# Scores in pairs, full units of the row maximum, and one ring of seven PSUM banks in a transformer block

**Trace summary.** The page is one execution under the profiler, slowest core; times in us unless marked ns, Lnnn a source line. Parts: engine busy times, 40 slices in busy tenths (PEclk is TensorE's granted clock), DMA queues, the critical chain, the costliest instruction groups (busy, mean ns, idle before and its releaser), DMA issues.

```text
span 778.7 us, 12573 instructions
## 1 busy us (share of the span) xinstructions
PE 748.2 (96%) x4792; PEld 539.2 (69%) x4792; DVE 447.8 (58%) x617; ACT 357.3 (46%) x701; POOL 40.7 (5%) x73
## 2 busy tenths in 40 slices
PE   4999999999999987999999999998899999999998
PEld 3788887888888754555655555554488788888886
DVE  4734366544777568877677777760177543453443
ACT  3433224434166600566677676677624333333331
POOL 4100010000212120000000000000021000000000
PEclk9999999999999995899999999999999999999999
DMA  8222622222015572450441514001002223223241
GB/s 306 85 81 90 274 82 82 94 108 81 1 54 203 196 188 35 87 93 9 87 72 24 94 27 68 5 5 43 1 2 81 82 85 117 82 85 118 81 135 54
DMA packets 23870, 67.99 MB, mean 87 GB/s; under 512 B 3060, under 2 KB 12148, under 8 KB 23364
## 3 DMA queue, kind: packets, MB, share of 16 engines
q1 hardware_dynamic: 23824, 67.36, 29.9%
HBM read 56.60 MB, written 12.06 MB: 88 GB/s over the span
## 4 chain that ended last, share of the span: by engine, by line
PE 91%; DVE 4%; ACT 3%; DMA 1%; issue 1%; SPq 0%; ACTq 0%; DVEq 0%
PE ring_ps L546 13%; PE ring_ps L548 13%; PE ring_ps L547 12%; PE bank L736 9%; PE bank L721 9%; PE bank L546 7%; PE bank L547 7%; PE bank L548 7%; PE ring_ps L674 6%; PE bank L725 3%; DVE maxp L1125 3%; PE ring_ps L681 2%; ACT probs L914 1%; PE ring_ps L696 1%; PE bank L652 1%; DMA raw<-w_ffn 1%
## 5 line engine op out<-in xcount | busy, mean ns | idle before, releaser
L914 ACT ACTIVATE probs<-bank 128x512 f32<-128x512 f32 (+3 forms) x366 | 160.3, 496 | 114.9 <-PE bank L725 90.8
L1125 DVE TENSOR_REDUCE maxp<-ring_ps 128x2 f32<-128x1024 f32 (+4 forms) x153 | 171.1, 1158 | 53.8 <-PE ring_ps L681 28.0
L546 PE MATMUL ring_ps<-xnT_hi,gu_hi 128*128 128x512 f32 x352 | 140.0, 398 | 3.0 <-DVE xnT_lo L963 2.7
L548 PE MATMUL ring_ps<-xnT_hi,gu_lo 128*128 128x512 f32 x352 | 139.5, 396 | 0.0
L547 PE MATMUL ring_ps<-xnT_lo,gu_hi 128*128 128x512 f32 x352 | 139.3, 396 | 0.0
L721 PE MATMUL bank<-rows 54*128 54x512 f32 (+3 forms) x366 | 125.4, 412 | 1.6 <-ACT probs L914 1.4
L674 PE MATMUL ring_ps<-rows 52*128 52x512 f32 (+3 forms) x384 | 109.2, 451 | 7.4 <-DVE maxp L1125 7.3
L721 PEld LDWEIGHTS bank<-rows 54*128 54x128 f32 x366 | 60.5, 188 | 65.4 <-ACT probs L914 62.1
L1004 DVE TENSOR_TENSOR hid<-ring_ps,silu 128x512 f32<-128x512 f32 x44 | 30.4, 691 | 100.5 <-PE ring_ps L548 95.0
L839 ACT ACTIVATE hid_hi<-hid 128x512 fp32r<-128x512 f32 x44 | 27.8, 632 | 129.1 <-DVE hid L1004 129.1
L736 PE MATMUL bank<-probs,v_aug 128*32 128x512 f32 (+3 forms) x768 | 82.1, 499 | 3.4 <-ACT oT L898 2.1
(11 more groups left out here) (92 smaller groups left out, 872.7 us busy)
## 6 DMA issues: line engine op xcount, KB each, us to landing
raw<-w_ffn SPq DMA_DIRECT2D x44, 768.0 KB, 4.4
qk_scr<-parts SPq DMA_DIRECT2D x4, 2048.0 KB, 7.1
rows<-qk_scr SPq DMA_DIRECT2D x28, 256.0 KB
rows<-qk_scr SPq DMA_DIRECT2D x36, 128.0 KB
raw_qkv<-w_qkv SPq DMA_DIRECT2D x1, 3072.0 KB, 11.3
x_tok<-x SPq DMA_DIRECT2D x8, 256.0 KB, 5.6
y<-x_tok SPq DMA_DIRECT2D x8, 256.0 KB, 3.6
xn<-w_out SPq DMA_DIRECT2D x1, 1024.0 KB, 4.7
```

What stands on the lines that cost most here:

```text
L546: pe.matmul(dst, a_hi, b_hi, start=start, stop=False)
L548: return pe.matmul(dst, a_lo, b_hi, start=False, stop=stop)
L914: act.activation(probs[:, u % 3, h, 0:width], bank_b(s, u, h)[0][:, 0:width], ACT.Exp).then_inc(probs_done, 1)
L1125: dve.reduce_max(dst, src, AX_X).then_inc(ring_a_used, 1)
```

**Starting point.**

- time, median of 3: 784.1 us (781.7 to 798.77)
- profiled execution: 780.53 us, its span 778.7 us
- TensorE matmul busy: 748.2 us, 96% of the span
- VectorE busy: 447.8 us, 58%
- ScalarE busy: 357.3 us, 46%
- chain that ended last, by engine: PE 91%, DVE 4%, ACT 3%
- row maximum, L1125: 171.1 us in 153 instructions
- exponential, L914: 160.3 us in 366 instructions
- granted TensorE clock, mean: 0.982

**Computes.**

```python
x = x + 0.5 * ffn(layernorm(x))                      # FFN width 1376, SiLU gate
qkv = clip(layernorm(x) @ w_qkv.T, -8, 8)
q, k, v = split(qkv); q = layernorm(q) * q_ln_w + q_ln_b; k = layernorm(k) * k_ln_w + k_ln_b
scores = (q @ k.T) * 16 ** -0.5 + slopes * (key_pos - query_pos)   # per head, masked to key <= query
probs = softmax(scores)
x = x + (probs @ v) @ w_out.T
x = x + 0.5 * ffn(layernorm(x))
```

**Change tried.** The four heads' scores of a key group are computed in pairs. The matmuls of the two halves of the partitions stand alternately, and so do their masks, where before each head's matmul and its two masks stood together. For groups of 256 and 128 columns both pairs share their two banks, one mask matmul covers both, and one exponential covers two heads. The units of the maximum are all full: 18 units of 2 x 512 columns, where before a full quad had 19 units, 15 of 1024 columns and 4 of 768; query tiles 0 and 2 of a half share a unit. A mask matmul of a unit covers two blocks where it has two on the diagonal. The partial maxima have four places for each tile, and the join is a reduction over them. One ring of seven banks (0 to 6), given out in program order, serves scores, maxima, the transposes of the maxima and of the outputs; a unit or a pair takes two banks, and where these are not neighbours (6 and 0) the maximum is reduced in two instructions. A fixed string of letters gives TensorE's order in each place (s a pair of scores, m a unit, v the values, o an output, T the maxima). All 18 units of the first quad are spread over the projection of the values, where before six were.

```diff
-def chunk(t, half):
-    diag = t // HT == half
-    return t, half, (t % HT + 1) * P if diag else HALF, diag
-def pairs_of(t, half):
-    return [(((t, half),), (j,)) for j in range(2)]
-EARLY_UNITS = [(((0, 0),), (0, 1)), (((1, 0),), (0, 1))] + pairs_of(2, 0) + pairs_of(3, 0)
-WIDE_UNITS = [u for t in range(HT, NT) for u in pairs_of(t, 0)]
-LATE_UNITS = [(((5, 1),), (0, 1))] + pairs_of(6, 1) + pairs_of(7, 1)
-FIRST_UNITS = EARLY_UNITS + WIDE_UNITS + [(((4, 1),), (0, 1))] + LATE_UNITS
-ZIP_UNITS = LATE_UNITS + EARLY_UNITS[1:]
-UNITS = [(((0, 0), (4, 1)), (0, 1))] + [u for i in range(len(WIDE_UNITS)) for u in WIDE_UNITS[i:i + 1] + ZIP_UNITS[i:i + 1]]
-UNITS += ZIP_UNITS[len(WIDE_UNITS):]
-assert len(UNITS) == 19 and len(FIRST_UNITS) == 20
+BOTH = (0, 1)
+FAR_UNITS = [((t,), 0, (j,)) for t in range(HT, NT) for j in BOTH]
+NEAR_UNITS = [[((b * HT, b * HT + 2), b, (j,)) for j in BOTH] + [((b * HT + 3,), b, (j,)) for j in BOTH] +
+              [((b * HT + 1,), b, BOTH)] for b in range(2)]
+FIRST_UNITS = NEAR_UNITS[0] + FAR_UNITS + NEAR_UNITS[1]
+EARLY = len(NEAR_UNITS[0])
+UNITS = [u for i in range(EARLY) for u in [NEAR_UNITS[0][i]] + FAR_UNITS[i:i + 1] + [NEAR_UNITS[1][i]] +
+         FAR_UNITS[EARLY + i:EARLY + i + 1]]
+assert len(UNITS) == 18 and sorted(UNITS) == sorted(FIRST_UNITS)
+def blocks_of(unit):
+    tiles, half, pairs = unit
+    key = half * HALF
+    if len(tiles) == 2:
+        return [(0, P, tiles[0], key, pairs[0]), (P, HALF - P, tiles[1], key, pairs[0])], slice(0, 4, 3)
+    width = HALF // len(pairs)
+    diagonal = tiles[0] // HT == half
+    return [(i * width, width, tiles[0], key, j) for i, j in enumerate(pairs)], \
+        slice(2 // len(pairs) + (len(pairs) == 1), 4, len(pairs)) if diagonal else None
...
-def steps_of(s):
-    uses = [[[] for _ in range(QH)] for _ in range(NG)]
...
+ORDER = ("smsmv", "ssomvT", "ssmv", "smsmv", "smvm", "sv", "smsmv", "smvosm", "smv", "smv", "smsmv", "smmsv")
+ORDER_0 = ("mmTmmmmm", "", "", "", "", "", "smsmv", "smsmv", "smmv", "smv", "smsmv", "smsmv")
+def order_of(s):
     if s < 0:
...
-OUT_PLACE = {1: LAG + 2, 0: (LAG + HT + 2) % NG}
-MAX_PLACE = 1
-EARLY = len(EARLY_UNITS)
-EARLY_FROM = 4
-WHILE_MOVED = 5
-MAX_BEHIND = 2
...
+        return [[("max", 0, k) for k in range(len(FIRST_UNITS))]]
+    places, units, outs = [], iter(range(len(UNITS))), iter(range(2))
+    for p, letters in enumerate(ORDER if s else ORDER_0):
+        g, u = (s, p - LAG) if p >= LAG else (s - 1, p - LAG + NG)
+        before = (g, u - 1) if u else (g - 1, NG - 1)
+        i, place = 0, []
+        for what in letters:
+            if what == "s" and 0 <= g < NQ:
+                place.append(("score", g, u, i))
+                i += 1
+            elif what == "v" and 0 <= before[0] < NQ:
+                place.append(("value",) + before)
+            elif what == "m" and s < NQ - 1:
+                place.append(("max", s + 1, next(units)))
+            elif what == "T" and s < NQ:
+                place.append(("maxT", s))
+            elif what == "o" and s > 0:
+                place.append(("out", s - 1, next(outs)))
+        places.append(place)
+    return places
...
+def banks_of(s, score):
+    if s == NQ:
+        return (4, 5, 6) if score else (0, 1)
+    return (0, 1, 2, 3) if s < 0 else (0, 1, 2, 3, 4, 5, 6)
+def columns(u):
+    b, kt, q0, diag = KEY_GROUPS[u]
+    return (b + 1) * HALF - q0
+def n_exps(u):
+    return QH if columns(u) > HALF // 2 else 2
+PER_QUAD = sum(n_exps(u) for u in range(NG))
+def exps_to(g, u):
+    return g * PER_QUAD + sum(n_exps(v) for v in range(u))
+def fills():
+    last = {bank: (0, 0) for bank in range(7)}
+    table, at, used, read = {}, {}, 0, 0
+    for s in range(-1, NQ + 1):
+        for what in (w for place in order_of(s) for w in place if w[0] != "value"):
+            score = what[0] == "score"
+            ring = banks_of(s, score)
+            first = at.get(ring, 0)
+            at[ring] = first + (2 if score or what[0] == "max" else 1)
+            taken = sorted(ring[i % len(ring)] for i in range(first, at[ring]))
+            free_a, free_b = (max(last[bank][i] for bank in taken) for i in range(2))
+            if score:
+                table[what] = taken, free_a, free_b, read + 1
+                for bank in taken:
+                    read += 1
+                    last[bank] = 0, read
+            else:
+                used += 1
+                table[what] = taken, free_a, free_b, used
+                for bank in taken:
+                    last[bank] = used, 0
+    return table
+FILLS = fills()
...
+            n, places, units = max((t - EARLY_FROM) * DT + dt, 0), (NT - EARLY_FROM) * DT, len(FIRST_UNITS)
+            return units * n // places, units * (n + 1) // places if t >= EARLY_FROM else 0
...
+                        if k == EARLY:
+                            pe.wait_ge(rows_in[0], 16 * n_rows_dma)
+                        max_unit(0, k)
...
-            def max_unit(r, unit, slot):
-                chunks, js = unit
-                blocks = [(c, j) for c in chunks for j in js]
-                for i, (c, j) in enumerate(blocks):
-                    t, half, width, diag = chunk(*c)
+            def wait_banks(what):
+                taken, used, read, n = FILLS[what]
+                atleast(pe, ring_a_used, used)
+                atleast(pe, probs_done, read)
+                return [bank[i] for i in taken]
+            def max_unit(g, k):
+                ps, slot = wait_banks(("max", g, k)), g % SLOTS
+                blocks, diagonal = blocks_of(units_of(g)[k])
+                for c, width, t, key, j in blocks:
                     for a in range(2):
                         own = slice(a * RG, a * RG + ROW_MAX)
-                        ins = pe.matmul(ring_ps[:, 2 * r + a, i * width:(i + 1) * width],
-                                        rows[slot][own, 0, j, t * P:(t + 1) * P],
-                                        rows[slot][own, 1, j, half * HALF:half * HALF + width],
-                                        start=True, stop=not diag)
-                    for k in range(2 if diag else 0):
-                        for a in range(2):
-                            own = slice(a * RG, (a + 1) * RG)
-                            ins = pe.matmul(ring_ps[:, 2 * r + a, (i + 1) * width - P:(i + 1) * width],
-                                            steps[own, k, :], mask[own, k, :], start=False, stop=k == 1)
-                return ins
-            def ring_a_use(s, k, use, next_slot):
-                kind, what = use
-                r, ago = unit_a(s, k)
-                atleast(pe, ring_a_used, use_base(s) + (k + 1 - ago))
-                if kind == "max":
-                    ins = max_unit(r, what, next_slot)
...
+                        ins = pe.matmul(ps[a][:, c:c + width], rows[slot][own, 0, j, t * P:(t + 1) * P],
+                                        rows[slot][own, 1, j, key:key + width], start=c == 0,
+                                        stop=diagonal is None and c + width == HALF)
+                for k in range(2 if diagonal else 0):
+                    for a in range(2):
+                        own = slice(a * RG, (a + 1) * RG)
+                        dst = ps[a].rearrange("p (c w) -> p c w", w=P)[:, diagonal, :]
+                        ins = pe.matmul(dst, steps[own, k, :],
+                                        mask[own, k, :].unsqueeze(1).to_broadcast([RG, dst.shape[1], P]),
+                                        start=False, stop=k == 1)
+                ins.then_inc(ring_a_done, 1)
...
-            def scores(s, u, h, slot):
-                b, kt, q0, diag = KEY_GROUPS[u % NG]
-                width = (b + 1) * HALF - q0
-                ps, ago = bank_b(s, u, h)
-                if ago is None:
-                    pe.wait_ge(ring_a_used, use_base(s))
-                else:
-                    atleast(pe, probs_done, s * (NG * QH) + (QH * u + h + 1 - ago))
-                own, j = slice(h % 2 * RG, h % 2 * RG + N_ROWS), h // 2
-                ins = pe.matmul(ps[:, 0:width], rows[slot][own, 1, j, kt * P:(kt + 1) * P],
-                                rows[slot][own, 0, j, q0:q0 + width], start=True, stop=not diag)
+            def scores(g, u, i):
+                b, kt, q0, diag = KEY_GROUPS[u]
+                slot, width, pairs = g % SLOTS, columns(u), (i,) if n_exps(u) == QH else BOTH
+                if u == 0 and i == 0:
+                    pe.wait_ge(max_in[slot], 32 * (g // SLOTS + 1))
+                ps = wait_banks(("score", g, u, i))
+                for c, j in enumerate(pairs):
+                    for a in range(2):
+                        own = slice(a * RG, a * RG + N_ROWS)
+                        ins = pe.matmul(ps[a][:, c * width:(c + 1) * width], rows[slot][own, 1, j, kt * P:(kt + 1) * P],
+                                        rows[slot][own, 0, j, q0:q0 + width], start=c == 0,
```

(200 more changed lines are left out.)

93 lines of the change are left out of this document (20 added, 73 removed).

**Effect.** The edit saved 1.4% of the run time.

The changed kernel takes 770.62 us (median of 4, 770.01 to 771.19) beside 782.9 us before: ratio 0.9859, 95% interval 0.9837 to 0.988. The kernel is faster by 1.4%, which is within 2%. One of the four times before, 798.77 us, is of a slow run and is left out of the ratio; without it the median before is 781.7 us. The profiled execution has a span of 768.9 us, 9.8 us less than 778.7 us. The forecast was 757 us; the direction is right and 770.6 lies in the range, but less than half of the forecast gain of 27 us arrived.

The account below looks back on a forecast made before the run. TensorE was taken to limit the quads before, vector work after; 27.5 us a quad over seven quads saves about 31 us, net 27 with waits given back at the start: 784 to 757 us, range 736 to 780.

Parts of the forecast that it names:

- the start: First part of the kernel: VectorE already limits there, so some waits come back; about 31 us saved becomes net 27.
- the last step: End of the last quad: with the early maxima, the last quad was to give little more than the quads' 31 us.
- The failed step: Quads: TensorE limits through order; alternating halves and 40 fewer of 224 scores and masks bring it to 22 to 25 us.
- that the vector work then limits: Quads after the change: reductions stay near 22 us, VectorE is busy 24 us a quad, plus about 0.7.
- what each engine has to do after: Per quad: TensorE 22 to 25 us, VectorE 24 plus about 0.7, ScalarE slightly less than 22.
- the saving per quad: Each quad goes from about 32 us to 27.5 us.
- the number of quads: The saving was counted over seven quads, about 31 us in all.
- The coupling: Quads: three engines at 21 to 25 us, coupled in order by seven banks, fit imperfectly, so 27.5 us a quad.
- way to the other side: Quads: late reductions hold up the common ring, clock falls from 1.00 to 0.78, kernel near 802 us; slower by over 2%: 0.11.

**Why the prediction was wrong, in size and in cause.**

**The main cause of the gain is the common ring of seven banks.** With the banks divided as before (three for scores, four for the rest), each head waiting for its own bank, and everything else of the change kept, a quad of four heads took 31.8 us and the kernel 795.1 us; with the common ring 28.7 us and 770.6 us; the kernel before had 31.6 us a quad. Without the ring nothing of a quad's gain of 2.9 us is left. The ring in the old program, without the other parts of the change, was not run, so it is not shown that the ring alone would give all of it. That the kernel gained 12 us and not 27 has three reasons: six quads gained 16.8 us in place of 31, the start lost 4.4 us, and the last step lost 2.6 us.

**The failed step: where TensorE's time in a quad goes.** The forecast held that TensorE limits a quad because heads are written one after the other and 40 extra mask instructions stand among them, and it gave the common ring no part in the gain. Order and extra instructions are worth next to nothing. With the common ring, and each pair waiting once for both of its banks, writing the pairs head by head again left 28.8 us a quad and 772.3 us; separate masks again left 28.85 us and 773.9 us. What kept the halves of the array apart before was in large part that the second head waited for a bank: between 360 and 480 us the weight loads for the scores waited 29.5 us for exponentials in the kernel before, and after the change for none; 12.3 us of waits for VectorE's reductions came in their place. In the run with divided rings one head's matmul stands at 406.35 us and the next at 407.28 us, behind an exponential. With both banks free they start as one, in either written order. The forecast took from the timeline of the kernel before that, where one head's matmul and masks stand in one piece, the next head waits for that order. One such head starts 0.25 us behind the last, at 408.55 us after 408.30, and just before it an exponential ended, at 408.49 us (lines of the timelines of TensorE and ScalarE):

```profile
408.01 0.30 PE L721 MATMUL bank<-rows 54*128 54x128 f32 x1
...
408.11 0.38 ACT L914 ACTIVATE probs<-bank 128x256 f32<-128x256 f32 x1 [0.83 <-PE bank L725]
...
408.55 0.32 PE L721 MATMUL bank<-rows 54*128 54x128 f32 x1
```

The step before it, 408.01 to 408.30 us, is as long, and no exponential ended in it. Something other than a bank, the order or the wait that stands between two heads, may have kept these two apart. The common ring with a wait for each head was not run, and this part stays open.

**Also failed: that the vector work then limits.** The forecast let VectorE and ScalarE limit a quad once TensorE had less to do. With VectorE's reductions halved a quad still took 28.7 us; a lighter ScalarE was not tried. About 24.9 us of the chain of a quad are TensorE's.

**Right, or nearly: what each engine has to do after.** VectorE was put at 24 to 25 us a quad; it is busy for 99.49 of 120 us, 23.8 us a quad. TensorE was put at 22 to 25 us and has 24.9 us on the chain. ScalarE was put slightly below 22 us and has 84.09 of 120, 20.1 us.

**Mis-sized: the saving per quad and the number of quads.** The forecast had 32 to 27.5 us, 4.5 us; measured are 31.56 to 28.67 us, 2.9 us. The coupling, what a quad takes above the work of its busiest engine because the engines wait for each other, was put at 2.5 us above TensorE's 25 and is 3.8 us. By the chains it is no single engine's: with the reductions halved, waits for ScalarE stood where VectorE had been, at the two places where the program's order puts several units in a row or the output's copy before the next values. The forecast also counted seven quads; six gained, 16.8 us in all instead of 31.

**Mis-sized: the start.** 4 us were allowed as given back over the first part and the rest. The start alone is 4.4 us later: the first copy of maxima comes 2.3 us later, and the first interval takes 29.1 us where it took 27.0. The changed program spreads all 18 first units over the projection of the values, and the sixth waits for rows that a DMA brings; the projection behind it in TensorE's program waits too. The stretch 280 to 290 us before and after, and the first matmul behind the wait:

```profile
280.00:290.00 10.00, 8.15 (x45) 4.78 (x44) 7.18 (x8) 0.00 (x0) 1.75 (x1) 1.00 0.74 152
280.00:290.00 10.00, 3.84 (x9) 2.12 (x10) 3.69 (x4) 0.00 (x0) 2.10 (x1) 0.63 0.72 151
...
286.16 0.80 PE L692 MATMUL ring_ps<-rows 52*128 52x512 f32 x2 [6.35 <-DMA rows<-bias_scr]
```

TensorE stood still for 6.35 us, and the clock fell earlier than before. All seven traces with the change show this wait, 6.3 to 7.3 us long, and a first copy of maxima at 308.9 to 313.5 us, where it stood at 307.1 before. No run took the wait away, so how much of the 4.4 us is its is not shown.

**Missed: the last step.** The forecast expected a little more from it. From the last copy of maxima to the end the kernel lost 2.6 us. TensorE waits there for exponentials, the granted clock falls to 0.71 over 520 to 540 us (before: 1.00), and a group of values at full width takes 1.86 us instead of 1.06. With one more bank for scores there, four in place of three, the clock stayed 1.00 and the kernel took 762.6 us, 8 us less. That a pair takes two banks at a time is not the whole reason: with each head waiting for its own bank of the three the clock fell to 0.56 over 20 us of that step as well, and the end took 264.1 us. The kernel before had three banks too and kept 1.00; which part of the change makes three too few stays open. The forecast's way to the other side, gaps that bring the clock down, did happen, but in this step and at the start, and not in the quads, which kept 1.00.

That 770.6 us lies in the range of 736 to 780 is in part luck: the quads gained by a cause that the forecast did not name, and the two ends lost 7.0 us where 4 were allowed.

What the Trainium skill says in "TensorEngine Tiling (Array Packing)", section PSUM Bottleneck, that tiling makes TensorE faster but not the reading of PSUM, agrees with this case: with divided rings the weight loads waited for ScalarE's reads, 23.3 of 120 us, and with the common ring they did not.

**What to carry to other kernels.**

Before crediting an order of instructions, look for what the second of a pair waits for: here half-array matmuls ran side by side when both PSUM banks were free, and a ring too small for that hid its cost inside a TensorE that counts as busy. When several consumers drain PSUM at uneven times, one ring in program order can be worth more than one ring each; here units that take two banks were held up by a ring of three (33.3 us a quad) and not by one of seven (28.7 us). Check the ring of every stage, the last one too: where banks are short, the gaps can cost the clock on top. When work is spread into an earlier stage, look for what it waits for there, since what stands behind it in the program waits too.

**What the runs showed of the hardware.**

- A TensorE shown busy for 39.96 of 40 us was no engine at its limit. A quad took 9% less time (28.67 for 31.56 us) after the change, and the same instructions took 31.8 us with the banks divided and 28.7 us with the common ring.
- Matmuls on different halves of the rows did not start in the order of the program: with matmul, mask, mask written for one half and then for the other, both matmuls stood ahead of the four masks (409.15 and 409.49 us). The Trainium skill, "TensorE: Matmul & The Clock Gate", Part 2, "Step-by-step: what each phase is for", says that TensorE pulls weight loads ahead while the matmuls stay in program order. This trace differs for matmuls on different row groups, and the measurement decides.
- Masks of 2 x 128 columns or twice as many of 128 cost the same within 0.2 us a quad (28.67 and 28.85 us).
- The granted clock fell from 1.00 to a mean of 0.71 over 20 us in which TensorE had shown 16.74 us busy, and did not fall with 16.55 us busy in the run with four banks, where the instructions were 148 instead of 104. The shown busy time alone did not tell the two apart, since at the lower clock the same instructions take longer.
